# Two attention hops: fewer filler matmuls and a later look-up in the second, root, node masks and scaling moved in the first

## The diff under test

In the second hop PE has one step of 8 fillers in a round instead of steps of 16, 4 and 4, and `look_up` comes behind both `turn_chances` instead of between them. In the first hop DVE makes the inverse root (`square`, `weigh`, `improve`) of an octet one round later, behind the next `scores`; `find_nodes` goes from the head of its round to the end, before `have_square`; ACT scales the rows (`scale_rows`) at the head of the next round instead of at the end of this one.

```diff
@@ DVE, first hop @@
-                    steps = [(find_nodes, 3), (find_slots, 1), (scores, 2)]
-                    steps += [(guard, 1), (part(add_self, 0), 1)] if not own_pe else []
-                    steps += [(part(add_up, 0), 1),
-                             (maximum, 2), (part(add_self, 1), 1), (part(add_up, 1), 1), (have_square, 1), (square, 1), (weigh, 1),
-                             (improve, 1)]
+                    steps = [(scores, 2), (square, 0), (weigh, 0), (improve, 0), (guard, 1), (part(add_self, 0), 1), (part(add_up, 0), 1),
+                             (maximum, 2), (part(add_self, 1), 1), (part(add_up, 1), 1), (find_nodes, 3), (find_slots, 2), (have_square, 1)]
@@ ACT, first hop @@
-                    steps = [(lambda o: measure(o, 0, 3), 1), (part(chances, 0), 2), (part(chances, 1), 2), (decay, 2),
-                             (part(take_chances, 0), 2), (lambda o: measure(o, 3, 5), 1), (part(take_chances, 1), 2),
-                             (lambda o: inv.guess(act, w.shift, o), 1), (part(scale_rows, 0), 1), (part(scale_rows, 1), 1)]
+                    steps = [(part(scale_rows, 0), 0), (part(scale_rows, 1), 0), (lambda o: measure(o, 0, 3), 1), (part(chances, 0), 2),
+                             (part(chances, 1), 2), (decay, 2), (part(take_chances, 0), 2), (lambda o: measure(o, 3, 5), 1),
+                             (part(take_chances, 1), 2), (lambda o: inv.guess(act, w.shift, o), 1)]
@@ PE, second hop @@
-                    steps += [(spread, 2), (part(aggregate, 3), 1), (part(fill, 16), 2), (part(turn_chances, 0), 2), (look_up, 3),
-                             (part(fill, 4), 2), (part(turn_chances, 1), 2), (part(fill, 4), 2)]
+                    steps += [(spread, 2), (part(aggregate, 3), 1), (part(fill, 8), 2), (part(turn_chances, 0), 2),
+                             (part(turn_chances, 1), 2), (look_up, 3)]
```

## The program it belongs to

```python
def agg(x):
    a_input = jnp.concatenate([x[head], x[tail]], axis=-1)
    e = jnp.sum((a_input @ fc_w.T + fc_b) * rel_e, axis=-1)
    e = jnp.where(e > 0, e, 0.2 * e)
    m = jax.ops.segment_max(e, head, num_segments=N)
    ex = jnp.exp(e - jax.lax.stop_gradient(m)[head])
    denom = jax.ops.segment_sum(ex, head, num_segments=N)
    w = ex / denom[head]
    agg_emb = jax.ops.segment_sum(x[tail] * w[:, None], head, num_segments=N)
    return agg_emb + x
for _ in range(n_hops):                       # n_hops = 2
    x = agg(x)
    norm = jnp.maximum(jnp.linalg.norm(x, axis=-1, keepdims=True), 1e-12)
    x = x / norm
```

## The kernel as it stood

| | |
|---|---|
| time, median of 3 runs | 6918.03 us (6917.98 to 6920.88) |
| the profiled execution | 6914.26 us, span 6912.5 us |
| mean granted TensorE clock | 0.928 |
| busy over the span | PE 89%, DVE 75%, ACT 61%, POOL 57% |
| first hop (l2a), first to last aggregation | about 3943 to 4822 us |
| second hop (l2b), first to last aggregation | about 4875 to 5838 us |

### One profiled run, no edit

How to read it: one execution, slowest core, us unless ns; L and a number is a source line. 1 busy time by engine, 2 the same in 40 slices (tenths; PEclk the granted TensorE clock), 3 DMA queues, 4 the chain that set the end, 5 groups by cost and what they waited for, 6 DMA issues and landing times. The chain is left out here.

```text
span 6912.5 us, 161536 instructions
## 1 busy us (share of the span) xinstructions
PE 6174.7 (89%) x34976; PEld 4985.1 (72%) x35081; DVE 5202.3 (75%) x17621; ACT 4240.3 (61%) x14612; POOL 3966.0 (57%) x3682
## 2 busy tenths in 40 slices
PE   6676899998789998989999888888899998999999
PEld 2222788887788877779999766666677776888888
DVE  9888788888656655247777677777677776889998
ACT  0000799997214443248888666666688887777777
POOL 6677777776736666764444444444555555444443
PEclk9555999999889999999999899999899999999999
DMA  1200676776656666667777566666677776444444
GB/s 40 6 2 2 190 199 194 194 199 206 184 164 190 197 195 195 198 194 222 222 222 223 174 201 202 201 201 184 189 217 214 215 215 186 120 126 125 127 125 119
DMA packets 1165457, 1171.57 MB, mean 169 GB/s; under 512 B 308211, under 2 KB 1039755, under 8 KB 1164574
## 3 DMA queue, kind: packets, MB, share of 16 engines
q1 hardware_dynamic: 1007326, 953.22, 45.2%
q0 software_dynamic: 158016, 217.06, 13.4%
HBM read 961.54 MB, written 392.35 MB: 196 GB/s over the span
## 5 line engine op out<-in xcount | busy, mean ns | idle before, releaser
L208 POOL DMA_INDIRECT landing_first<-messages,by_dst_meta x768 | 825.1, 1074 | 696.3 <-PE l1b_ps_b L1481 368.9
L208 POOL DMA_INDIRECT landing_last<-x,by_dst_meta x384 | 438.6, 1142 | 557.4 <-PE l_ps_a L1618 484.3
L1926 POOL DMA_INDIRECT landing_last<-x,by_src_meta x408 | 411.8, 1009 | 468.0 <-PE l2a_ps_g L2225 278.0
L1926 POOL DMA_INDIRECT landing_last<-z,by_src_meta x408 | 413.5, 1013 | 448.9 <-PE l2b_ps_g L2225 318.4
L208 POOL DMA_INDIRECT landing_first<-in_x,by_src_meta x384 | 415.7, 1083 | 118.4 <-issue 112.6
L917 ACT ACT_TABLE_LOAD x1 | 1.3, 1283 | 701.7 <-PEq L117 701.7
L1479 PE MATMUL l1b_ps_b<-root,l1b_x_t 128*128 128x256 f32 x1600 | 425.3, 388 | 0.0
L941 PE MATMUL l_ps_b<-l_w,l_both 128*128 128x256 f32 x1624 | 423.3, 384 | 0.0
L944 PE MATMUL l_ps_b<-l_w,l_agg_t 128*128 128x256 f32 x1624 | 420.6, 382 | 0.0
L1479 PE MATMUL l1a_ps_b<-root,l1a_x_t 128*128 128x256 f32 x1584 | 415.9, 385 | 3.9 <-issue 2.3
L1435 ACT ACTIVATE l1a_x_t<-l1a_ps_x,by_dst_first 128x256 f32<-128x256 f32 x400 | 167.9, 471 | 396.4 <-PE l1a_ps_x L1467 396.4
(11 more groups left out here) (391 smaller groups left out, 20192.0 us busy)
## 6 DMA issues: line engine op xcount, KB each, us to landing
l_both<-in_x_both SPq DMA_DIRECT2D x416, 256.0 KB
l2a_x<-x SPq DMA_DIRECT2D x53, 1216.0 KB
z<-l2a_result SPq DMA_DIRECT2D x400, 152.0 KB
x<-l1b_result SPq DMA_DIRECT2D x392, 152.0 KB, 3.1
l2b_x<-z SPq DMA_DIRECT2D x53, 1024.0 KB
l1b_x<-h SPq DMA_DIRECT2D x408, 128.0 KB
l1b_res<-x SPq DMA_DIRECT2D x408, 128.0 KB
l2b_res<-x SPq DMA_DIRECT2D x51, 1024.0 KB
```

The costliest lines, as they stand in the source:

```text
L208: pool.indirect_dma_start(gathered[:, slot, 0:D], None, source[0:count, :], bass.IndirectOffsetOnAxis(ap=rows, axis=0), bounds_check=limit ...
L1926: pool.indirect_dma_start(gathered[:, k, :], None, x_in[0:N_NODES, :], bass.IndirectOffsetOnAxis(ap=rows, axis=0), bounds_check=limit, oob ...
```

## On the chip

New time over old: 1.029, so slower.

The changed kernel takes 7118.8 us against 6918.0 us before (medians of eight runs each), a ratio of 1.029 (95% interval 1.0276 to 1.0304): 200 us slower. In the profiled execution, the span grew from 6912.5 to 7116.8 us. Both hops lost. Read from the first to the last start of their aggregation matmuls, the first hop went from 877.9 us (3942.8 to 4820.7) to 999.1 us, the second from 962.6 us (4874.9 to 5837.5) to 1044.3 us, together +203 us.

The account below looks back on a forecast made before the run. Second-hop rounds were bound by POOL's gathers, the diagonals and PE's groups behind them: 10.3 + 2.2 + 5.2 + 0.3 = 18.0 us, taken as 18.2. Sum: 6918 - 40 (second hop) + 10 (first hop) = 6888 us, between 6835 and 6945.

Parts of the forecast that it names:

- The fillers as a cost: Second hop: sixteen fillers leave, 2.8 us of PE at full clock; rounds 0.8 us shorter, about 40 us gained.
- five groups of matmuls: Second hop, from the diagonals to the fourth aggregated item: about 1.0 us each, 5.2 us in the sum.
- the 18.2 us that the prediction named: Second hop: forecast round length, just above the 18.0 us the loop cannot go under.
- The 0.36 us of a filler: Second hop: average filler cost on PE, laid to the granted clock of 0.92; nearer 0.18 us at full clock.
- The half clock as the rival: Second hop: fewer fillers, PE idles, half clock several times as often; 1.3 us more per round, about 6985 us; slower: 0.25.
- The late one-hot: First hop: serial path through root, one-hot, look-up and handing over, 16.9 us a round; up to 10 us lost.
- the idle time around the root: First hop: about 1.3 us a round, given back in a serial path through PE; net 0.1 to 0.2 us more.

## Looking back

### Why the prediction was wrong

**Main cause.** The change lets TensorE wait, and it then does the matmuls behind the wait at half clock; in the first hop the late masks also delay the gathers. In the second hop the fillers that went away had covered the waits: with the fillers cut alone and nothing else touched, that hop took 1044.9 us at a granted clock of 0.82, against 962.6 us at 0.94 before and 1044.3 us in the changed kernel. In the first hop the one-hot masks, made at the end of DVE's round, let TensorE wait about 2 us in front of the look-up: with the masks alone back at the head of the round, that hop took 859.4 us at full clock against 999.1 us.

**The fillers as a cost.** The prediction took the 16 fillers that leave for 2.8 us of TensorE's time in a round of the second hop, and forecast 40 us of gain. It added the round up from eight gathers (10.3 us), the diagonals (2.2 us), and five groups of matmuls of about 1.0 us each with 0.3 us of handing over, 5.5 us in all. The step that failed is that it priced these five groups at full clock after the fillers were gone. The path itself was right: in the changed kernel TensorE waits for the diagonals, and POOL then waits about 8.2 us for those groups, not 5.5 us, because the first of them run at half clock (2.07 us for four own-row matmuls, against 1.12 us at full clock). That makes rounds of 20.7 us. In a run with 32 fillers and the look-up behind both turnings, at a granted clock of 1.00, POOL waited 5.8 us and the rounds took 18.2 to 18.4 us, the 18.2 us that the prediction named; it was reached by adding fillers and not by cutting them. Instead of 40 us gained, the second hop lost 82 us.

**The 0.36 us of a filler.** The prediction laid this record length to the clock. The record of one filler is 0.33 us long even at full clock, as neighbours overlap; the busy time for one was 144.8 us for 688, or 0.21 us, against 0.17 us at full clock (3.48 us for twenty). The sum used the full-clock value, so this misreading did not move it.

**The half clock as the rival.** The prediction named it for the second hop, at 1.3 us a round and 6985 us, and gave it a quarter. It is what came there: with the fillers cut alone the kernel took 6987.9 us, and the hop lost 1.6 us a round. For the first hop it had no such term. The rows before spoke for it more than a quarter: at 24 fillers and 0.92 to 0.96 of clock the second hop was already losing rounds to the half clock, so the fillers were just short of enough, not too many. The Trainium skill says of this clock, in "TensorE: Matmul & The Clock Gate", section "What's actually happening": "the default state is throttled, and activity releases the throttle." The runs agree as far as fillers cover the waits: the second hop stood at 0.82 with 8 fillers, 0.94 with 24 and 1.00 with 32. With 20, of which twelve stood behind the look-up, after the first waits of the round, it stood at 0.81.

**The late one-hot.** That it makes a serial path of masks, look-up and scores was right, and worth little in the forecast (16.9 us a round, up to 10 us lost). The 16.8 us that it started from was one round; the average before was 17.4 us. The round of this hop became 19.9 us on average, and the hop lost 121 us. Two terms were missing. First the clock: ten fillers put into the wait in front of the look-up, in the changed kernel, brought the hop from 999.1 to 923.7 us, 75 us. Then the gathers: the ten aggregation matmuls that free the first gather buffer stand behind the look-up on TensorE's list. In a round at full clock with the late look-up the first gather started 3.2 us behind the scores instead of 0.8 us, and the next scores waited for the landing of the eight gathers. The two rounds compared were 17.85 and 16.77 us long; by them this would be 54 of the remaining 64 us, an estimate. The prediction had added up DVE's steps and one look-up, and had no term for the gathers.

**Root and scaling.** The prediction gave the idle time around the root, about 1.3 us a round, as hidden by the new order and then lost again. With the masks at the head, and the root and the scaling at their new places, the first hop took 859.4 us against 877.9 before: 18 us gained, or 0.4 us a round. DVE then waits for the gathered rows instead (0.4 and 0.8 us in two rounds), so the gathers seem to have kept the rest; no run separates this.

**The later look-up of the second hop.** Moved alone, with all 24 fillers kept, it cost 25 us (987.2 against 962.6 us); TensorE then waits 1.4 us a round for the diagonals. With the fillers cut it adds nothing.

**What stays open.** That each fall of the clock follows a wait is read from the timelines; why one wait is followed by a fall and another of the same length is not settled. In the first hop of the kernel before, TensorE waited 67.1 us in 35 rounds for the scores, 1.9 us each, and the clock stayed at 0.99. In the changed one it waited 2.0 us for the one-hot (60.5 us in 30 rounds), between a turning of four matmuls and the short look-up, and the clock was 0.86. How much of the 64 us that the ten fillers left in the first hop is the gathers and how much the clock is not separated either. The kernel with the better half of each hop (masks at the head, both waits filled) was not run.

### What to carry to other kernels

Before filler matmuls are cut, look at the granted clock of the stretch. If it is under 1.0, as the 0.92 here, the fillers may be too few or at the wrong place, and their busy time is not what a cut gives back. Price the matmuls behind a new wait at half clock as well as at full clock. Put fillers right in front of each wait, the first wait of a round before all: behind a fall of the clock they ran at half speed themselves and delayed the work (4.09 us for twelve instead of 2.15). And when a step is moved later on one engine, follow its consumer on the other engine's list too: the work queued behind it is delayed with it, and may hold a buffer that a transfer waits for.

### What the runs showed of the hardware

Two things I had not expected. The same number of matmuls and the same length of waiting per round can stand at a granted clock of 0.99 or of 0.86; in the two kernels the wait lies at another place of the round, and that this is the reason is not shown. And the effect of fillers is not monotonic in their number: second hop with 8 in a round 1044.3 us, with 20 (8 ahead of the turnings, 12 behind the look-up) 1116.9 us, with 24 (16, 4 and 4) 987.2 us, with 32 (16, 4 and 12) 933.8 us, all in the same order of steps.
